# Rotary add of a windowed-attention stage moved wholly to GpSimd, and a Newton product written in place in PSUM

**Profiler page.** The page is one execution under the profiler, slowest core; times in us unless marked ns, Lnnn a source line. Parts: engine busy times, 40 slices in busy tenths (PEclk is TensorE's granted clock), DMA queues, the critical chain, the costliest instruction groups (busy, mean ns, idle before and its releaser), DMA issues.

```text
span 4552.2 us, 163023 instructions
## 1 busy us (share of the span) xinstructions
PE 3829.0 (84%) x68384; PEld 2395.5 (53%) x68384; DVE 3521.2 (77%) x4504; ACT 2787.1 (61%) x4567; POOL 2002.6 (44%) x1406
## 2 busy tenths in 40 slices
PE   4888958888888888888898788888888898888887
PEld 1344426656446666456666356664456664466653
DVE  4666438888768888668888588887688987698886
ACT  2566636666556666556666566665566665566664
POOL 2222115555425565246555155554255652365550
PEclk6799968999999999989999899999899998999999
DMA  0000015555425555246555055553255562355550
GB/s 26 2 3 3 2 51 158 165 153 166 116 65 155 163 164 162 60 114 169 156 166 157 24 158 158 158 162 113 59 150 167 157 174 62 106 164 158 161 159 37
DMA packets 310894, 535.57 MB, mean 118 GB/s; under 512 B 46448, under 2 KB 244720, under 8 KB 299760
## 3 DMA queue, kind: packets, MB, share of 16 engines
q1 hardware_dynamic: 310128, 524.76, 40.4%
HBM read 21.50 MB, written 4.19 MB: 6 GB/s over the span
## 4 chain that ended last, share of the span: by engine, by line
issue 32%; PE 18%; POOL 12%; DVE 11%; SPq 5%; DMA 3%; ACT 3%; POOLq 0%; DVEq 0%; ACTq 0%
POOL z L969 7%; POOL swapped L963 5%; SPq L893 4%; DVE qk_t L1344 3%; DMA swapped<-xn 3%; PE qk_psum L1284 2%; PE ow_psum L1289 2%; PE s_psum L1189 2%; PE ov_psum L1177 2%; DVE z L1327 2%; PE t_psum L1230 1%; DVE pr L1353 1%; DVE mx L1351 1%; PE s_psum L1284 1%; DVE o_t L1361 1%
## 5 line engine op out<-in xcount | busy, mean ns | idle before, releaser
L963 POOL TENSOR_TENSOR swapped<-swapped,rope 128x512 f32<-128x512 f32 x768 | 1097.8, 1450 | 1383.0 <-DMA swapped<-xn 1382.7
L1344 DVE SCALAR_TENSOR_TENSOR qk_t<-stage,z 128x1024 f32<-128x1024 f32 x384 | 671.7, 1749 | 29.3 <-DMA stage<-rnx 26.8
L969 POOL TENSOR_TENSOR z<-z,swapped 128x512 f32<-128x512 f32 x384 | 601.1, 1565 | 0.0
L1327 DVE TENSOR_TENSOR z<-z,swapped 128x512 f32<-128x512 f32 x384 | 475.2, 1237 | 101.6 <-POOL swapped L963 101.4
L1321 DVE TENSOR_TENSOR z<-qk_psum,rope 128x1024 f32<-128x1024 f32 x384 | 466.7, 1215 | 99.3 <-ACT xn L1021 98.9
L1177 PE MATMUL ov_psum<-xn,head_ones 128*32 128x128 f32 x6144 | 256.2, 285 | 315.8 <-DVE o_t L1361 259.5
L1058 ACT ACTIVATE v_in<-t_psum 128x512 f32<-128x512 f32 x384 | 230.1, 599 | 417.5 <-PE t_psum L1166 416.6
L1177 PEld LDWEIGHTS ov_psum<-xn,head_ones 128*32 128x32 f32 x6144 | 156.6, 111 | 612.5 <-issue 355.4
L1219 PE MATMUL ov_psum<-v_sh,pT 64*32 64x65 f32 x12288 | 384.2, 221 | 95.0 <-issue 71.4
L1219 PEld LDWEIGHTS ov_psum<-v_sh,pT 64*32 64x32 f32 x12288 | 325.7, 106 | 240.3 <-issue 239.9
L1021 ACT ACTIVATE xn<-qk_psum 128x1024 f32<-128x1024 f32 x384 | 391.5, 1019 | 90.6 <-PE qk_psum L1149 90.2
(11 more groups left out here) (155 smaller groups left out, 8212.9 us busy)
## 6 DMA issues: line engine op xcount, KB each, us to landing
swapped<-xn SPq DMA_DIRECT2D x768, 256.0 KB, 2.8
stage<-rnx SPq DMA_DIRECT2D x1536, 128.0 KB
v_sh<-v_in SPq DMA_DIRECT2D x96, 780.0 KB
v_sh<-v_in SPq DMA_DIRECT2D x96, 195.0 KB
stage<-in_w_qkv SPq DMA_DIRECT2D x6, 1536.0 KB, 6.6
w_o<-in_w_o SPq DMA_DIRECT2D x6, 512.0 KB, 3.3
x<-in_x_t SPq DMA_DIRECT2D x1, 2048.0 KB, 8.9
x_keep<-x SPq DMA_DIRECT2D x1, 2048.0 KB, 6.3
```

The source lines that it names most:

```text
L963: pool.tensor_tensor(x, x, rope[:, q, 1, :], ALU.mult).then_inc(other_ready, 1)
L969: pool.tensor_tensor(z[:, k, 0, :], z[:, k, 0, :], swapped[:, k, 0, :], ALU.add).then_inc(zq_ready, 1)
L1327: dve.tensor_tensor(z[:, k, 1, :], z[:, k, 1, :], swapped[:, k, 1, :], ALU.add).then_inc(zk_ready, 1)
L1344: dve.scalar_tensor_tensor(qk_t[:, k, :, WIN:WIN + S], rnb[:, k, :, :], RN_CLAMP, z[:, k, :, :], ALU.max, ALU.mult).then_inc(qk_ready, 1)
```

**Timings so far.**

| what | value |
|---|---|
| time, median of 3 runs | 4574.65 us (4559.36 to 4579.62) |
| profiled execution: its own time, span | 4554.3 us, 4552.2 us |
| busy: TensorE, VectorE, ScalarE, GpSimd | 84%, 77%, 61%, 44% |
| mean granted TensorE clock | 0.935 of full |
| one step, mean of three from 1050.17 to 1073.82 us | 7.88 us |
| chain that ended last: GpSimd add of queries, GpSimd sine product, VectorE normalising | 7%, 5%, 3% |

**Reference program.**

```python
q = l2norm(q) * qs            # t / max(||t||, 1e-12), per head of 64
k = l2norm(k) * ksc
q = q * cos * scale + rotate_half(q) * sin * scale
k = k * cos / scale + rotate_half(k) * sin / scale
out = local_attention(q, k, v)   # windows of 32, each looks back one window
```

**Patch.** GpSimd adds the rotated halves of the keys as well, right after those of the queries; VectorE's add of keys goes. One semaphore, raised twice in a unit, takes the place of two. The first product of the Newton step (squared root times sum of squares) is written over the sum of squares in PSUM, and VectorE's second step reads it from there. Because of that, TensorE waits for the second Newton step, where it waited for the first, before it writes into those banks of PSUM again.

```diff
-                def add_queries(l, n):
+                def add_parts(l, n):
                     k = n % 2
                     pool.wait_ge(own_ready, l * U + n + 1)
                     pool.wait_ge(other_ready, (l * U + n) * 2 + 1)
-                    pool.tensor_tensor(z[:, k, 0, :], z[:, k, 0, :], swapped[:, k, 0, :], ALU.add).then_inc(zq_ready, 1)
+                    pool.tensor_tensor(z[:, k, 0, :], z[:, k, 0, :], swapped[:, k, 0, :], ALU.add).then_inc(z_ready, 1)
+                    pool.wait_ge(other_ready, (l * U + n) * 2 + 2)
+                    pool.tensor_tensor(z[:, k, 1, :], z[:, k, 1, :], swapped[:, k, 1, :], ALU.add).then_inc(z_ready, 1)
...
                 def sum_squares(l, n):
                     elif n:
-                        pe.wait_ge(u_ready, l * U + n)
+                        pe.wait_ge(rnx_ready, l * U + n)
...
                 def values(l, n):
                     if n + 3 < U:
-                        pe.wait_ge(u_ready, l * U + n + 4)
+                        pe.wait_ge(rnx_ready, l * U + n + 4)
...
-                def add_keys(l, n):
-                    k = n % 2
-                    dve.wait_ge(own_ready, l * U + n + 1)
-                    dve.wait_ge(other_ready, (l * U + n) * 2 + 2)
-                    dve.tensor_tensor(z[:, k, 1, :], z[:, k, 1, :], swapped[:, k, 1, :], ALU.add).then_inc(zk_ready, 1)
-
                 def newton(l, n):
                     dve.wait_ge(root_sq_ready, l * U + n + 1)
-                    dve.tensor_tensor(newton_u.rearrange("p (k t) -> p k t", k=2), root_sq.rearrange("p (k t) -> p k t", k=2),
-                                      ss_psum, ALU.mult).then_inc(u_ready, 1)
+                    dve.tensor_tensor(ss_psum, root_sq.rearrange("p (k t) -> p k t", k=2), ss_psum, ALU.mult).then_inc(u_ready, 1)
                     dve.wait_ge(u_ready, l * U + n + 1)
-                    dve.scalar_tensor_tensor(rnx[:, n % 2, :], newton_u, 3.0, root, ALU.subtract, ALU.mult).then_inc(rnx_ready, 1)
+                    dve.scalar_tensor_tensor(rnx[:, n % 2, :].rearrange("p (k t) -> p k t", k=2), ss_psum, 3.0,
+                                             root.rearrange("p (k t) -> p k t", k=2), ALU.subtract, ALU.mult).then_inc(rnx_ready, 1)

                 def normalise_qk(l, n):
-                    dve.wait_ge(zq_ready, l * U + n + 1)
-                    dve.wait_ge(zk_ready, l * U + n + 1)
+                    dve.wait_ge(z_ready, (l * U + n) * 2 + 2)
...
                         if in_layer(s):
                             own_part(l, s)
-                        if in_layer(s - 1):
-                            add_keys(l, s - 1)
...
                         other_part(l, s)
-                        add_queries(l, s)
+                        add_parts(l, s)
```

More of the change, by code:

```diff
@@ L774, in program @@
         rnb = stage[:, 0:4 * S].rearrange("p (k q t) -> p k q t", k=2, q=2)
-        log_ss, root, root_sq, newton_u = (stage[:, 4 * S + 256 * i:4 * S + 256 * i + 256] for i in range(4))
+        log_ss, root, root_sq = (stage[:, 4 * S + 256 * i:4 * S + 256 * i + 256] for i in range(3))
         hid = z[:, :, :, :].rearrange("p k q t -> p (k q) t")
@@ L809, in program @@
         other_ready = sem("other_ready")
-        zq_ready = sem("zq_ready")
-        zk_ready = sem("zk_ready")
+        z_ready = sem("z_ready")
         ss_done = sem("ss_done")
@@ L880, in swap_halves @@
                     if n >= 2:
-                        sp.wait_ge(zq_ready, l * U + n - 1)
-                        sp.wait_ge(zk_ready, l * U + n - 1)
+                        sp.wait_ge(z_ready, (l * U + n) * 2 - 2)
                     for a in range(2):
@@ L973, in low_part @@
                     if b:
-                        pool.wait_ge(zq_ready, l * U + PAIRS * (b - 1) + 3)
+                        pool.wait_ge(z_ready, (l * U + PAIRS * (b - 1) + 3) * 2)
                     pool.wait_ge(xs_hi_ready, l * B + b + 1)
```

**Effect.** Faster: a run takes 4.2% less time than it did.

The kernel after took 4374.62 us (median of 4 runs, 4366.23 to 4388.98) against 4567.0 us of the kernel before, measured beside it: ratio 0.9581, 95% interval 0.9542 to 0.9621, or 192 us less. TensorE's mean granted clock was 0.935 of full before and 0.933 after in the profiled executions, so the gain does not come from the clock.

What follows compares the result with a forecast made beforehand. The prediction took TensorE and VectorE holding each other up in 384 steps as the bound, with TensorE's floor at 7.0 us; about half of 0.88 us won, 0.46 us x 384 = 177 us, gave 4398 us, range 4270 to 4540 us.

Steps and rivals of the forecast that it cites:

- What there was to win in a step: Pipelined steps: at most 0.88 us of a step, from a mean of 7.88 us down to TensorE's floor.
- the share that would be won: Pipelined steps: about half of the 0.88 us, 0.46 us x 384 = 177 us.
- a floor of about 7.0 us a step: TensorE in the pipelined steps: a step in which it did not stand for VectorE's output scaling took 6.99 us.
- The ceiling of 0.88 us a step: Pipelined steps: the most that can be won, given a mean step of 7.88 us and TensorE's floor of 7.0 us.
- The add's price: VectorE's add of keys in each step: 1.24 us, and 0.26 us of idle time before it, taken out.
- the second Newton step would lose most of what it waits for GpSimd: VectorE's second Newton step, 1.02 us in the long step: one operand in PSUM should remove most of its waiting.
- half of the win stays out because of collisions with the normalising: VectorE's normalising beside GpSimd work, 2.29 against 1.22 us: some collisions stay, so about half of 0.88 us is won.
- TensorE's wait for the second Newton step instead of the first: TensorE in each step: the later wait adds at most some tenths of a microsecond.
- The strongest way to the other side: GpSimd's chain, 1.57 us longer, delays the normalising in every step: about 8.0 us, 4620 us; chance of slower 0.08.

**Why the time came out as predicted, and where the reasoning missed.**

The prediction said 4398 us, by 0.46 us less in each of 384 steps, 177 us in all; measured were 4374.62 us, 192 us or 4.2% less than before. The cause of the gain has two parts. The larger is the add of keys: it stood in VectorE's order ahead of the maximum of the scores and waited there for GpSimd's sine product. With the add alone moved to GpSimd the ratio was 0.9709; with the whole change and an instruction of the add's form put back at its place behind the same wait, 3.1 of the 4.2 points were lost again (ratio 0.9891), and 175 of 384 maxima started late, against 167 before and none after. A late maximum makes the next Newton step late, and TensorE's attention values wait for that: 94 us in the kernel before, 33 us after, 172 us with the instruction put back. The smaller part is the second Newton step, which no longer has two operands in SBUF: alone it gave 0.9827, and TensorE's wait for the output scaling, ahead of its sums of squares, fell from 260 to 54 us.

That the time came so close to the forecast is in part luck. What there was to win in a step was put too low, 0.88 us in place of 1.2, and the share that would be won too high, half in place of some 0.4; the two errors nearly cancel. Step by step:

- That TensorE and VectorE hold each other up, with a floor of about 7.0 us a step, held roughly. With the value shift left out, the median step was 7.15 us, a quarter of the steps took less than 6.95 us, and the maximum on VectorE waited for TensorE's scores in all 384 steps.
- The ceiling of 0.88 us a step was mis-sized. It came from a mean step of 7.88 us, taken from three steps; over the whole run the mean step before was 8.19 us, so that 1.2 us lay above the floor. The change won 0.47 us of it.
- The add's price was put down as its length and the wait ahead of it, 1.24 + 0.26 us of VectorE. The length counted little: a product of two SBUF operands in the same form, waiting for nothing and placed ahead of the cosine product, added 937 ns a step and 360 us in all and cost 48 us (ratio 0.9687), as the maximum had 676 us of waiting to give. With the wait and at the add's place it cost some 140 us. So what counted was the wait in an engine that works in order, together with what follows from it: released by the end of one GpSimd instruction, the add met the start of the next, and in all 166 cases took about 1.75 us in place of 0.68 us. That made the maximum late, and with it all that stands behind it. How much is the wait and how much the longer add was not separated; an instruction with an operand in PSUM behind the same wait was not tried.
- That the second Newton step would lose most of what it waits for GpSimd held: 677 to 424 ns, where 0.43 us is its unhindered time. What was not foreseen is that the normalising behind it gained too, 1749 to 1502 ns with the Newton part alone. Where a Newton step had been slow, the normalising behind it took 2.13 us on average, else 1.54 us; I read this as two such instructions in a row, each delayed by one of GpSimd's. The page "SBUF — State Buffer" of the Trainium skill, in "SBUF: two separate sides", says that a VectorE instruction with two SBUF inputs and a GpSimd instruction that reads SBUF compete for a pair of ports that they share: whichever starts first holds it for the whole instruction, and the other blocks. The trace agrees, with a VectorE add of 1.75 us that ends 0.55 us behind a GpSimd instruction of 1.27 us that had started 0.07 us ahead of it.
- That half of the win stays out because of collisions with the normalising was the step that failed. The collisions are there (normalising over 1.35 us in 154 of 384 steps, 190 before), but the trace of the kernel after has six of eight steps at 7.2 to 7.4 us and every fourth at about 9 us: there the SyncE queue issues the two DMAs of the value shift ahead of the spreading of the norms. The normalising waits for these norms, 69 us in the whole run, and TensorE stops in the middle of the scores, 64 us in 35 stops, all behind a shift. With the shift left out (the attention values are then not those of the reference), the kernel took 4246.56 us (ratio 0.9328), some 115 us less than the kernel after by the ratios, with 172 slow normalisings still in it. The mean step was then 7.33 us, so that at most some 0.3 us a step above the floor is left for the collisions and all else. In the kernel before only one place in the period of eight stood out, at 9.31 us against 7.9 to 8.2 us: by these steps the shift weighed less there. What leaving it out of that kernel would give was not tried.
- That TensorE's wait for the second Newton step instead of the first would cost at most some tenths of a microsecond a step held. TensorE's waits ahead of the attention values grew with the Newton part alone from 94 to 147 us, 0.14 us a step, and fell to 33 us in the whole change, where the maximum is no longer late.
- The strongest way to the other side, GpSimd's longer chain making z late or its new add delaying the normalising in every step, did not occur: the normalising waited 5.6 us for z in the whole run and was slow in fewer steps than before, and GpSimd's adds became shorter, 1.57 to 1.30 us. Its 8.0 us a step was also more than its own sum gives: 8.42 less 0.68 us is 7.74 us, below the mean step that the prediction started from.

Open: the two parts alone gave 2.9 and 1.7 points, together 4.6, against 4.2 for both; the difference is within the intervals. Which part of the value shift weighs most, its issue, its traffic or TensorE's wait for it, was not tried, and why TensorE stops in the scores behind a shift is not shown.

**What to carry to other kernels.**

Look at an instruction's place in an in-order engine before its length: one that waits for another engine, ahead of an instruction on the loop, can cost far more than one of the same form that waits for nothing (some 140 us against 48 us here), and moving it to the engine that it waits for takes that wait out of the order. Count the steps in which the instruction on the loop started without a wait of its own, and take the mean step from the whole run, not from three steps. After a gain, look at the steps by their position in the period: the limit that remains may sit in every fourth step and on another queue.

**What the runs showed of the hardware.**

A VectorE instruction of 128x512 in float32 with two SBUF operands that was released by GpSimd's finishing collided with GpSimd's next instruction each time. In 166, 168 and 169 cases in three kernels it started 0.06 to 0.10 us behind that instruction, ended 0.55 us behind its end, and took 1.75 us, against 0.68 us unhindered. The same form with one operand in PSUM kept its 682 ns. Issuing four DMAs of 128 KB on the SyncE queue of the kernel after took 2.86 us on average, and 4.77 us behind 975 KB of other DMAs. TensorE stopped for 0.6 to 2.7 us within a run of matmuls, without a wait in the program, in 35 of the 96 steps behind such DMAs, each time 2.3 to 2.8 us behind the start of a 16 KB packet of the instruction queue.
